# One of two node tiles of the hidden layer crossed outside TensorE, in a graph-network kernel

**Trace summary.** How to read it: one execution, slowest core, us unless ns; L and a number is a source line. 1 busy time by engine, 2 the same in 40 slices (tenths; PEclk the granted TensorE clock), 3 DMA queues, 4 the chain that set the end, 5 groups by cost and what they waited for, 6 DMA issues and landing times.

```text
span 893.8 us, 18740 instructions
## 1 busy us (share of the span) xinstructions
PE 869.8 (97%) x6762; PEld 838.6 (94%) x6762; DVE 738.1 (83%) x2263; ACT 671.7 (75%) x1319; POOL 630.0 (70%) x726
## 2 busy tenths in 40 slices
PE   7899999999999999999999999999999999999985
PEld 6899999999999999999999999999999999999984
DVE  3968888988888888888898888888888888877587
ACT  4666788777788777778877778877777887677665
POOL 5665777777777777777677777777777767766654
PEclk7999999999999999999999999999999999999989
DMA  7101111111011121101111101111110111111111
GB/s 205 55 25 36 48 37 59 61 59 47 28 47 60 60 61 48 48 30 55 61 60 60 40 33 48 60 61 59 48 48 26 60 61 61 48 36 37 36 36 48
DMA packets 51709, 46.82 MB, mean 52 GB/s; under 512 B 3362, under 2 KB 47138, under 8 KB 51618
## 3 DMA queue, kind: packets, MB, share of 16 engines
q1 hardware_dynamic: 51618, 45.63, 16.1%
HBM read 28.84 MB, written 16.78 MB: 51 GB/s over the span
## 4 chain that ended last, share of the span: by engine, by line
PE 86%; DVE 7%; ACT 4%; issue 1%; POOL 1%; DMA 0%; POOLq 0%; ACTq 0%; SPq 0%; DVEq 0%
PE ps L366 73%; PE ps L545 5%; PE ps L554 4%; PE ps L485 3%; DVE hid L1001 1%; DVE stats L896 1%; PE ps L586 1%; DVE op_low L870 1%; ACT cur L625 1%; DMA adj<-in_adjT_dram 0%; DVE hid L882 0%; ACT op_high L649 0%; DVE ps L980 0%; PE ps L393 0%; DVE tmp L1019 0%
## 5 line engine op out<-in xcount | busy, mean ns | idle before, releaser
L1071 POOL TENSOR_TENSOR rows_low<-cur,rows_high 128x512 fp32r<-128x512 f32 x128 | 153.8, 1201 | 68.6 <-ACT rows_high L642 38.3
L1148 POOL TENSOR_TENSOR small<-small,minus_half 128x2 f32<-128x2 f32 x160 | 111.0, 694 | 118.7 <-DVE small L905 112.9
L1071 POOL TENSOR_TENSOR op_low<-hid,op_high 128x512 fp32r<-128x512 f32 x96 | 123.7, 1289 | 43.0 <-ACT op_high L649 42.8
L687 ACT ACTIVATE op_high<-ps 128x512 fp32r<-128x512 f32 x160 | 95.6, 598 | 76.1 <-PE ps L366 45.1
L870 DVE TENSOR_TENSOR op_low<-ps,op_high 128x512 fp32r<-128x512 f32 x160 | 106.5, 666 | 11.6 <-ACT op_high L687 11.4
L625 ACT ACTIVATE cur<-tmp,small 128x256 f32<-128x256 f32 x128 | 70.0, 594 | 32.1 <-DVE small L914 32.1
L697 ACT ACTIVATE hid<-ps,c_t 128x256 f32<-128x256 f32 x128 | 53.6, 474 | 32.3 <-PE ps L366 32.3
L896 DVE BATCH_NORM_STATS2 stats<-tmp 128x6 f32<-128x256 f32 x192 | 71.6, 416 | 1.1
L914 DVE TENSOR_SCALAR small<-small 128x1 f32<-128x1 f32 x256 | 42.4, 207 | 32.5 <-POOL small L1148 32.3
L1001 DVE SCALAR_TENSOR_TENSOR hid<-hid 128x512 f32<-128x512 f32 x32 | 35.5, 1110 | 37.3 <-ACT hid L722 37.2
L649 ACT ACTIVATE op_high<-hid 128x512 fp32r<-128x512 f32 x96 | 60.7, 633 | 7.3 <-DVE hid L934 5.3
(11 more groups left out here) (181 smaller groups left out, 3109.2 us busy)
## 6 DMA issues: line engine op xcount, KB each, us to landing
adj<-in_adjT_dram SPq DMA_DIRECT2D x32, 256.0 KB, 3.1
cur<-in_x_dram SPq DMA_DIRECT2D x32, 256.0 KB, 2.7
blocks<-hid SPq DMA_DIRECT2D x32, 256.0 KB, 2.0
hid<-blocks SPq DMA_DIRECT2D x32, 256.0 KB, 2.9
out_dram<-hid SPq DMA_DIRECT2D x32, 256.0 KB, 2.1
tmp<-in_C_dram SPq DMA_DIRECT2D x3, 256.0 KB, 7.0
raw_W<-in_W1T_dram SPq DMA_DIRECT2D x1, 512.0 KB, 3.7
raw_W<-in_W2T_dram SPq DMA_DIRECT2D x1, 512.0 KB, 6.5
```

Source lines behind the costliest of these rows:

```text
L687: nc.scalar.activation(op[q][0][:, :, :], bank[q][0], ACT.Copy).then_inc(sc_done[q], 1)
L1071: return nc.gpsimd.tensor_tensor(dst, whole, f32(high), ALU.subtract)
L1148: nc.gpsimd.tensor_tensor(col(q, RS), mv(q)[:, :, 1], minus_half[:, :], ALU.pow)\
```

**Starting point.**

| what | value |
|---|---|
| time of the profiled execution | 895.85 us |
| its span on the core | 893.8 us |
| busy: TensorE matmul, VectorE, ScalarE, GpSimd | 869.8, 738.1, 671.7, 630.0 us |
| TensorE's granted clock, mean | 0.988 of full speed |
| DMA queue of the transfers | 45.63 MB, 16.1% of 16 engines |
| x2's blocks to DRAM, 256 KB, issue to landing | 2.0 us (median of 32) |
| x2's blocks back from DRAM, 256 KB | 2.9 us (median of 32) |
| relu of all of h in place, ScalarE L706 | 1060 ns each, 32 times |
| chain that ended last, share by engine | PE 86%, DVE 7%, ACT 4% |

**Reference program.**

```python
def hypergraph_conv(x, adj, W, b):
    H = (adj != 0).astype(x.dtype)
    w = adj.reshape(N, -1)[:, :C]
    xw = jnp.einsum('ncd,hd->nch', x, W)
    Dn = 1.0 / jnp.einsum('nce,ne->nc', H, w)      # where > 0
    Be = 1.0 / H.sum(axis=1)                       # where > 0
    m = Be[:, :, None] * jnp.einsum('nce,nch->neh', H, xw)
    return Dn[:, :, None] * jnp.einsum('nce,neh->nch', H, m) + b

h = jax.nn.relu(hypergraph_conv(x, adj, W1, b1))   # 256 nodes x 512 hidden features
h = layer_norm(h, gamma, beta)
y = hypergraph_conv(h, adj, W2, b2)                # 512 -> 256 features
x = _layernorm(x + (y + x))                        # then three more layers
```

**Modification.** The first node tile still goes through TensorE: four transposes into one PSUM bank in place of eight into two. The second node tile is turned by VectorE in blocks of 32 x 32 into a buffer of its own, written to DRAM, read back in its places into a second buffer, rounded by ScalarE and its low part taken by GpSimd. These buffers are the raw weights' (`raw_W1`, `gW2`, `raw_W2`, `raw_WT`), one for each lane, free once the weights are split. The relu is done for each node tile by itself, and the product with W2 goes node tile by node tile: `Pa` does all of tile 0, `Pm` and `Pb` do tile 1. The number of product matmuls is the same. A scratch of another set-up step (`wa_scratch`) moves to lane 3's `hid`. All strings of turns and the orders of the set-up steps are new.

```diff
-            def h_transpose(b):
-                def step(q, it):
-                    pe.wait_ge(*after("Upre0", q, it))
-                    pe.wait_ge(*after("Upre1", q, it))
-                    for f in range(T * b, T * b + T):
-                        for t in range(T):
-                            last = nc.tensor.transpose(bank[q][b][:, f % T, t * P:(t + 1) * P],
-                                                       h512[q][:, t, f * P:(f + 1) * P], ident[:, :])
-                    last.then_inc(pe_done[q], 1)
+            def h_transpose(q, it):
+                pe.wait_ge(*after("Upre0", q, it))
+                for f in range(TH):
+                    last = nc.tensor.transpose(h0_T[q][:, f, :], h512[q][:, 0, f * P:(f + 1) * P], ident[:, :])
+                last.then_inc(pe_done[q], 1)
...
             def p_start(q, it):
                 pe.wait_ge(*after("hTl0", q, it))
-                product(tiles(q), big[q], W2p, range(0, T), F, stop=False).then_inc(pe_done[q], 1)
+                p_tile(q, 0, LEFT_HIGH, stop=False)
+                p_tile(q, 0, LEFT_LOW, start=False, stop=False).then_inc(pe_done[q], 1)
             def p_middle(q, it):
                 pe.wait_ge(*after("hTh1", q, it))
-                product(tiles(q), big[q], W2p, range(T, TH), F, passes=LEFT_HIGH, start=False,
-                        stop=False).then_inc(pe_done[q], 1)
+                p_tile(q, 1, LEFT_HIGH, start=False, stop=False).then_inc(pe_done[q], 1)
             def p_end(q, it):
                 pe.wait_ge(*after("hTl1", q, it))
-                product(tiles(q), big[q], W2p, range(T, TH), F, passes=LEFT_LOW, start=False)\
-                    .then_inc(pe_done[q], 1)
+                p_tile(q, 1, LEFT_LOW, start=False).then_inc(pe_done[q], 1)
...
+            def h_blocks(q, it):                                                       # VectorE
+                if it.first:
+                    free = ((low_set["W1"], 1), (centred, 1), (low_set["W2"], 1), (low_set["WT"], 1))[q]
+                    dve.wait_ge(*free)
+                dve.wait_ge(*after("h1", q, it))
+                nc.vector.transpose(h_turned[q].rearrange("p (s c b) -> p s c b", s=S, b=B),
+                                    h512[q][:, 1, :].rearrange("p (c b s) -> p s c b", s=S, b=B)).then_inc(dv_done[q], 1)
...
+            def h_away(q, it):                                                         # SyncE's queue
+                sp.wait_ge(*after("hB1", q, it))
+                sp.dma_start(h_scratch[q][:, :], h_turned[q]).then_inc(h_out[q], 16)
+            def h_home_again(q, it):
+                sp.wait_ge(h_out[q], it.count(16, 16))
+                sp.dma_start(h_crossed[q].rearrange("p (a e) -> p a e", a=S),
+                             h_scratch[q].rearrange("(a b) (s e) -> (b s) a e", b=B, s=S)).then_inc(h_back[q], 16)
...
+            def hidden_high_1(q, it):                                                  # ScalarE
+                act.wait_ge(h_back[q], it.count(16, 16))
+                nc.scalar.activation(h_parts[q][0], h_home[q], ACT.Copy).then_inc(sc_done[q], 1)
...
+            def hidden_low_1(q, it):                                                   # GpSimd
+                pool.wait_ge(*after("hTh1", q, it))
+                less(h_parts[q][1], h_home[q], h_parts[q][0]).then_inc(gp_done[q], 1)
...
             def hidden(t):
...
                     if it.first:
                         dve.wait_ge(loaded["b1"], 16)
+                        if q == LANES - 1:
+                            dve.wait_ge(v_summed, 1)
```

More of the change, by code:

```diff
@@ L18 @@
 LEAST = 1.2e-38
[L21 to L26, removed]
@@ L27 @@
-STEPS_PE = """Ka, K, Z, U1a, U1, U0, hT0, hT1, Pa, Pm, Pb, ya, y, Z1a, Z1, X1a, X1, S2a, S2, X2a, X2, S3a, S3, o3a, o3,
-    GTa, GT, agga, P1, agg, s_row, Ra, R, Oa, O"""
-ONCE_PE = """sums, sums2, vT"""
-TURNS_PE = """000w000110 0w00010011 1221120010 0112001001 2200200211 w211200120 1001133212 0131100303 3023231122
[11 rows of a table removed]
-    2331103131 3310222223 0301333002 1113122223 333"""
-STEPS_SC = """aTh, BHh, BHl, xh, Kh, Zh, hTh0, h, hTh1, Vh, x1, x1h, Z1h, X1f, X1h, S2h, X2f, X2h, S3h, x2, x2h, x2Th,
-    GTh, P1c, x3, tanh, x3h, exp, Ah, Rh, out"""
@@ L45 @@
-ONCE_SC = """W1h, C1h, C3h, C2h, WTh, wh"""
-TURNS_SC = """w000001110 1w2w1000w0 12w322w201 0121030031 3000021122 1001100120 1130001030 0221132131 0220310200
[9 rows of a table removed]
-    2303311220 2013323303 3113221023 3320203111 0233223313 2110333132 1220002033 0213301113 2122212333 32331023"""
-STEPS_DV = """HT, Be, dmax, drec, Dn, Kl, Zl, Upre1, Upre0, hTl0, bnh, aggrh, hTl1, V, t1, bn1, aggr1, nb1, Z1l, S2l, S3l,
-    degc, t2, x2B, bn2, aggr2, rdeg, nb2, GTl, u, t3, bn3, aggr3, sv, nb3, leaky, A, Rl, qinv, q, t4, bn4,
-    aggr4, nb4"""
@@ L60 @@
-ONCE_DV = """W1l, g2, centre, W2h, W2l, b2half, bb, cWT, wsub, va, vs, vrow, vsum, vc"""
-TURNS_DV = """00w110000w 0w0w0www00 100111022w 1w00101w02 222w131110 3210111221 0200000010 w22ww20210 0000033332
[14 rows of a table removed]
[L76 to L79, removed]
[6 rows of a table removed]
-    3212123323 31023"""
+ONCE_SP = """dgam, dc2, dW1, dW2, db2, db1, dc3, dbet, dC1, dc1, dC3, dC2, dWT, dw, dw0, da"""
@@ new lines @@
+TURNS_SP = """w w a0 w x0 w a1 w x1 a2 x2 w w w w w w w w H0 w w G0 a3 w x3 H1 G1 H2 G2 t0 b0 H3 t1 G3 b1 a0 x0 o0 a1 t2
+    b2 x1 H0 G0 a2 o1 t3 b3 x2 H1 G1 a3 o2 t0 b0 x3 H2 G2 a0 o3 t1 b1 x0 H3 G3 a1 o0 t2 b2 x1 H0 G0 a2 o1 t3 b3
+    x2 H1 G1 a3 o2 t0 b0 x3 H2 G2 a0 o3 t1 b1 x0 H3 G3 a1 o0 t2 b2 x1 H0 G0 a2 o1 t3 b3 x2 H1 G1 a3 o2 t0 b0 x3
+    H2 G2 a0 o3 t1 b1 x0 H3 G3 a1 o0 t2 b2 x1 H0 G0 a2 o1 t3 b3 x2 H1 G1 a3 o2 t0 b0 x3 H2 G2 a0 o3 t1 b1 x0 H3
+    G3 a1 o0 t2 b2 x1 H0 G0 a2 o1 t3 b3 x2 H1 G1 a3 o2 t0 b0 x3 H2 G2 a0 o3 t1 b1 x0 H3 G3 a1 o0 t2 b2 x1 H0 G0
+    a2 o1 t3 b3 x2 H1 G1 a3 o2 t0 b0 x3 H2 G2 a0 o3 t1 b1 x0 H3 G3 a1 o0 t2 b2 x1 H0 G0 o1 a2 t3 b3 H1 G1 x2 o2
+    a3 H2 G2 x3 o3 t0 b0 H3 G3 t1 b1 t2 b2 t3 b3 o0 o1 o2 o3"""
@@ new lines @@
+STEPS_PE = """Ka, K, Z, U1a, U1, U0, hT0, Pa, Pm, Pb, ya, y, Z1a, Z1, X1a, X1, S2a, S2, X2a, X2, S3a, S3, o3a, o3, GTa,
+    GT, agga, P1, agg, s_row, Ra, R, Oa, O"""
+ONCE_PE = """sums, sums2, vT"""
+TURNS_PE = """000000110w 1w11100120 2010w21122 2110023003 2002101021 1030101011 2231133110 0320002321 2130113122
[11 rows of a table added]
+    0231122333 3"""
+STEPS_SC = """aTh, BHh, BHl, xh, Kh, Zh, h1, h0, hTh0, hTh1, Vh, x1, x1h, Z1h, X1f, X1h, S2h, X2f, X2h, S3h, x2, x2h,
+    x2Th, GTh, P1c, x3, tanh, exp, x3h, Ah, Rh, out"""
@@ new lines @@
+ONCE_SC = """W1h, C1h, C3h, C2h, WTh, wh"""
+TURNS_SC = """00w0001011 120100w2ww 221103ww11 2031210203 3022030121 0100211301 1110302020 3301213121 0020010320
[10 rows of a table added]
+    3212030220 0331313210 2131220213 3233303123"""
+STEPS_DV = """HT, Be, dmax, drec, Dn, Kl, Zl, Upre1, Upre0, hB1, bnh, hTl0, aggrh, V, t1, bn1, aggr1, nb1, Z1l, S2l, S3l,
+    degc, t2, x2B, bn2, aggr2, nb2, GTl, rdeg, u, t3, bn3, aggr3, sv, nb3, leaky, A, Rl, qinv, q, t4, bn4,
+    aggr4, nb4"""
+ONCE_DV = """W1l, b2half, g2, centre, W2h, W2l, bb, wsub, cWT, va, vs, vrow, vsum, vc"""
@@ new lines @@
+TURNS_DV = """00w00001w1 0w20001210 1001ww1ww1 w1w1w30111 w232220w0w 0w21022211 1022213333 0123010000 2022032133
[14 rows of a table added]
+    3202101113 1232313303 2321120222 1331233230 3310300030 2310112122 1232123333 33"""
+STEPS_GP = """aTl, Bel, w_col, xl, xb, hTl1, rsh, Vl, rs1, x1l, x1b, X1l, X2l, rs2, x2l, x2Tl, rs3, s8, x3l, Al, rs4"""
+ONCE_GP = """C1l, C3l, C2l, WTl, wl"""
+TURNS_GP = """0000111122 2ww0w2100w 023110w133 0033102112 0211020022 1101033200 3112010001 3003322213 1110202301
[6 rows of a table added]
+    2012200332 1332331311 2003221301 3232011223 3033123"""
@@ L185, in graph_layers @@
         blocks_back = per_lane(lambda q: sem(f"blocks_back{q}"))
+        h_out = per_lane(lambda q: sem(f"h_out{q}"))
+        h_back = per_lane(lambda q: sem(f"h_back{q}"))
         const_set = sem("const_set")
@@ L249, in graph_layers @@
         eps_sum = {HIDDEN: FH * EPS_LN, HALVED: F * EPS_LN / 4, WHOLE: F * EPS_LN}
-        wa_scratch = raw_W1[:, :, 0:F]
+        wa_scratch = hid[LANES - 1][:, 0:T, :]
+        h_turned = [v.rearrange("p a b -> p (a b)")[:, 0:FH] for v in (raw_W1, gW2, raw_W2, raw_WT)]
+        h_scratch = per_lane(lambda q: nc.dram_tensor(f"h_blocks{q}", [P, FH], F32).ap())
+        h0_T = [bank[q][0].rearrange("p t f -> p (t f)").rearrange("p (k n) -> p k n", k=TH) for q in range(LANES)]
         x3_left = [[v[:, :, 0:P] for v in rows[q]] for q in range(LANES)], [[v[:, :, P + 1:2 * P + 1] for v in rows[q]]
@@ L261, in graph_layers @@
         x2_parts = per_lane(lambda q: [v.rearrange("p t k (a b) -> p (t k) a b", a=S) for v in x2_T[q]])
+        h_parts = [[v[:, :, P:2 * P].rearrange("p k (a b) -> p k a b", a=S) for v in big[q]] for q in range(LANES)]
+        h_crossed = [v.rearrange("p a b -> p (a b)")[:, FH:2 * FH] for v in (raw_W1, gW2, raw_W2, raw_WT)]
```

(80 more changed lines are left out.)

**Estimate beforehand.** The prediction took TensorE to bound the kernel between start-up and tail: 893.15 us less 13.9 us for the removed transposes gives 879.2 us, and 2 us for small waits makes 881 us, range 876 to 889.

**Effect.** Run time went up by 2.1%.

The kernel after the change takes 911.95 us (median, 911.23 to 912.5) against 892.87 us before (median of the runs beside it, 892.21 to 893.81): a ratio of 1.0212, 95% interval 1.0200 to 1.0225. It is 19.1 us slower. The profiled executions show 909.3 us of span against 893.8 us; this pair of spans differs by 15.5 us, since the profiled execution of before was one of its slower ones (895.85 us).

A forecast was written before the change was run, and what follows sets the result against it.

The forecast's parts named there:

- the 26.0 forecast: Steady part: the period of one graph in us, 26.44 less the 0.44 of the four transposes removed.
- Work that leaves TensorE leaves the time: Between start-up and tail: four transposes fewer per graph, 0.435 us, give back 13.9 us over 32 graphs.
- The new turns may leave small waits; I add 2 us.: Whole kernel: the engines' new orders may cause small waits, for which 2 us were added.
- the same 2 us: Start-up and tail, where TensorE is less busy, can give some back; one 2 us allowance also covers small waits.
- The longer way of the second tile: Second tile's path, 7.9 us longer with two DRAM landings; three other lanes cover it in the steady part.
- lanes without slack: Eight rounds each grow by 7.9 less 1.3 us: 53 us, ending at 932; a third gives 897. Slower: chance 0.06.
- The added work stays under TensorE: Steady part: VectorE gets some 13 us more, GpSimd 41 us; 87 to 88% and about 78% busy, both below TensorE.

**Why the prediction was wrong.**

The prediction was 881 us, faster by 12; the kernel got 19 us slower, at 911.95 us. The main cause is that the engines' new turns make TensorE wait for the others where it didn't before. In the steady part these are waits of 0.1 to 0.35 us at four places of each graph. They make its period 26.69 us, against 26.44 before and the 26.0 forecast. (O, o3, X2, K and R name products that TensorE computes for each graph, all of them outside the changed path.) The largest stands between K and o3: ScalarE plays K's high part, V's high part and tanh, VectorE plays the leaky step and S3's low part, one behind the other, and o3 waits for the end of it. The number that shows it: with the leaky step, which the change doesn't touch, done for one of its two node tiles and so 0.26 us shorter, that wait vanished, the period fell by 0.27 us and the time from 911.95 to 904.26 us. Of the 15.5 us by which the profiled spans differ, the steady part has 6.1 us; the start has 4.0 and the end 5.4 us, and the longest waits there are for steps that the change doesn't touch either. That the turns make these waits is shown in part: three of the four steady ones stay when the trip through DRAM or the added work is taken away (the one at X2 goes with the added work), but no run puts a single turn back and sees its wait go.

Point by point:

- **"Work that leaves TensorE leaves the time", 13.9 us for 128 transposes. This step failed first.** The price of the transposes was right: four take 0.44 us. What they are worth in time was not: with half of the transposes left out of the kernel before, and nothing else changed, it took 887.63 us against 892.18 beside it, 4.6 us less, and the period fell from 26.44 to 26.21 us. TensorE's 100 us of busy time in 100 us, and a chain that never left it, said that no other engine was ahead; they didn't say by how much. Half of the 0.44 us came back as waits, 0.11 us for S3's low part and 0.11 us at the matmuls that read GT's high part.
- **"The new turns may leave small waits; I add 2 us." This is the step that turned the sign.** Against the forecast period of 26.0 us the small waits are 0.69 us in each graph, 17 us over the 25 steady graphs: 0.25 at O for R's low part, 0.19 more than before at o3 for S3's, 0.15 at X2 for S2's, 0.11 at o3's first matmuls. Two are priced by runs: the one for S3's by the shorter leaky step, and the one at X2, which vanished when the new path's work was shrunk. The one at O is read from the traces and the order of the steps: U1 and U0 used to stand between O's two steps and now stand behind them. No run puts that place back alone, so its price in time isn't shown.
- **Start and end, covered by the same 2 us.** They are 4.0 and 5.4 us longer than before, where the forecast had them hardly changed. In the start TensorE waits 3.66 us in front of a set-up product (0.76 before), for a set-up step that VectorE plays later, and 3.11 us in front of the first graph's R, for ScalarE's high part of the attention matrix; right after that its granted clock is 0.50 for 3.4 us. Both waits are as long when nothing waits for the trip through DRAM. With the added work shrunk from the second round on, the end part, from the 28th graph's product P1 on, is still 118.2 us (117.8 with it, 112.4 before), and without waiting for the trip it is 116.7 us. So the larger part of what the end lost lies with the turns. In the start no run separates the turns, the order of the set-up steps and loads and the added work, which were changed together, nor what the clock adds at either place.
- **The longer way of the second tile, 7.9 us, covered by the other lanes.** Right: with the parts taken before the trip the kernel took 912.99 us, no less than with it. The rival that I priced, lanes without slack, had the right sign by the wrong means: the way of one graph had room, the turns between graphs had none.
- **The added work stays under TensorE.** Right in size: VectorE 87.6, GpSimd 75.6 us busy of 100, against 87 to 88 and 78 forecast. Not free: shrinking the second tile's block transpose and its two parts took 0.18 us off the period and gave 908.26 us, 3.7 us less. The forecast put this at nothing, as it looked only at whether each engine stays below TensorE. It also left out the relu's second instruction, 5.9 us more on ScalarE, which no run prices.
- **Turns as such.** They were treated as a detail and move more than the change itself. The same instructions on the same data took 944.75 us with four places of the repeating order put back as before, and 957.06 us with three others exchanged, against 911.95 us.

Open: whether some order of turns brings the new path to the 26.0 us that TensorE's own work allows. Four other orders were slower. With the leaky step shortened the waits at O and X2 still kept the period at 26.42 us, so the wait that was shown to bind is one of several.

**What to carry to other kernels.**

When engines play fixed orders on several pieces of work at once, a full engine in the profile doesn't tell what its relief is worth: leave the work out and time that, before building the new path. Then lay TensorE's starts over one period beside the spacing that it has where nothing is waited for: each longer distance is a wait, and together they are what the period has above TensorE's own work. Shorten one step on the way to such a wait by a known time and see whether the period follows. And never judge a change of data path that comes with new turns by its data path alone; reorder with every wait of the moved step on the list, the ones for other engines' queues too.

**What the runs showed of the hardware.**

A wait of 0.06 to 0.24 us in front of a matmul costs TensorE more than the wait: the pair behind it takes 0.35 us of its timeline in place of 0.24, in both kernels. Pipelined durations of 0.28 us hide such gaps, so TensorE shows 99.6 us busy of 100 though small waits make up 0.69 us of each 26.69. They didn't lower its clock in the steady part: the granted clock was 1.00 from 400 to 500 us before and after. In the start of the kernel after it was 0.50 from 106.60 to 110.03 us, where TensorE had idled 3.11 us: the stretch has 15 matmuls, and the 4.0 us behind it, from 110 us on at 1.00, have 33.

Halving the columns of VectorE's in-place step (512 to 256 on 128 partitions) took 0.26 us off its 1.16 us, so by a straight line through the two, an estimate, 0.63 us of it doesn't depend on the columns.
